# A GNN, LSTM and GNN kernel: LayerNorm statistics over two interleaved graphs, written-out instruction orders, and a part of the last normalization on VectorE

### Which function is being tuned?

```python
# block 1
h = relu(adj @ (x @ Wg0 + bg0));  h = relu(adj @ (h @ Wg1 + bg1))
for p in 1..4:                      # LSTM over windows of p nodes
    last = lstm_last(Wih[p-1], Whh[p-1], bih[p-1], bhh[p-1], windows(h, p))
    h[:, p-1::p] = last
x = layernorm(x + h)                # over the 128 features, eps 1e-5
# block 2
agg = A_hat @ x                     # A_hat: normalized adjacency
h = relu(batchnorm(agg @ W1.T + b1))
out = batchnorm(h @ W2.T + b2)      # statistics over all graphs and nodes
x = layernorm(x + out)
```

### Which lines change?

Three parts. First, `bn_stats` keeps apart the elements at even and at odd places of what it reads. Before, it read one graph's 128 features, and small steps on VectorE joined the two halves of each row. Now it reads two graphs interleaved, 256 elements with a stride of 128 between neighbours, so that even places are one graph and odd places the other; mean and squared sum of each graph are then written directly, three numbers each.

```diff
 def row_stats(t, bn_t, n):
-    for b in range(4):
-        last = ve.bn_stats(bn_t[:, 4 * n + b, :], t[:, b * P:(b + 1) * P])
+    for b in range(0, 4, 2):
+        pair = t[:, b * P:(b + 2) * P].rearrange("p (b d) -> p d b", b=2)
+        last = ve.bn_stats(bn_t[:, 4 * n + b:4 * n + b + 2, :].rearrange("p b s -> p (b s)"), pair)
     return last

-def row_moments(bn_t, comb_t, veps_t, step):
-    mean_e, m2_e, mean_o, m2_o = (bn_t[:, :, n] for n in (1, 2, 4, 5))
...
+def row_veps(bn_t, veps_t):
+    return ve.tensor_scalar(veps_t, bn_t[:, :, 2], 1.0 / P, EPS, ALU.mult, ALU.add)
...
-def row_steps(bn_t, comb_t, veps_t, step):
...
+def row_minus_mean(u, at):
+    ve.tensor_scalar(minus_mean[u][:, at], bn[u][:, at, 1], -1.0, None, ALU.mult)
```

```diff
-def plan_order(halves):
...
+LOOP_CHUNKS = (3, 7)
+ORDER = {
+    "PE": (
+        "f",
+        "f",
...
+        "befoooooffffoooffffeeoffffoooooooffffooeeffffeooobbbbfoeoobbbbffofooooebooeeeeboooooooobooeefooo"
...
```

```diff
+            BY_VECTOR = (1, 3)
...
+            def second_set(u, chunk, done):
+                dve.wait_ge(y_rstd[u], done)
+                for b in range(4):
+                    at = slice(b * P, (b + 1) * P)
+                    last = ve.tensor_scalar(z[:, bass.ds(chunk, 1), 1, at].rearrange("p o n -> p (o n)"),
+                                            row_bank[u][1][:, at], bn[u][:, 4 + b, 1:2], rstd[u][:, 4 + b:5 + b],
+                                            ALU.subtract, ALU.mult)
+                return last
...
             with dve.Fori(1, LAST) as t:
-                for u in range(4):
-                    row_terms(t, u, (t + 1, u))
+                row_terms(t, 0, (t + 1, 0))
+                second_set(3, 8 * t - 1, t).then_inc(y_second[3], 1)
+                row_terms(t, 1, (t + 1, 1))
+                row_terms(t, 2, (t + 1, 2))
+                second_set(1, 8 * t + 3, t + 1).then_inc(y_second[1], 1)
+                row_terms(t, 3, (t + 1, 3))
...
             with act.Fori(1, LAST) as t:
                 for u in range(4):
                     act.wait_ge(y_shift[u], t + 1 + (u == 0))
-                    normed_rows(t, u).then_inc(y_norm[u], 1)
+                    normed_rows(t, u, sets_here(u)).then_inc(y_norm[u], 1)
+                    if u == 1:
+                        act.wait_ge(y_full[0], 2 * t + 3)
+                        activation(scaled[0][:, 1, :], z[:, bass.ds(8 * t + 9, 1), 0, :].rearrange("p o n -> p (o n)"),
+                                   ACT.Identity, bias=small[:, 2:3], scale=small[:, 1:2]).then_inc(y_scaled[1][0], 1)
```

More of the change, by code:

```diff
@@ L149, in back_stage @@
     for n in range(2):
[L150 to L154, removed]
+        ops.append(("DVE", ("back", "stats", n), 2 * vector_us(2 * P), [("back", "residual", n)]))
+    ops.append(("DVE", ("back", "moments"), 0.08, [("back", "stats", 1)]))
+    ops.append(("POOL", ("back", "rstd"), 1.62, [("back", "moments")]))
     for n in range(2):
@@ L197, in count_signals @@
     return total, at
[L201 to L210, removed]
-}
@@ L215 @@
[L215 to L324, removed]
-    ('DVE', 'back', ('back', 'stats', 1)): -0.4,
-    ('DVE', 'back', ('back', 'moments', 0)): -0.3,
-    ('DVE', 'back', ('back', 'moments', 2)): -0.25,
-    ('DVE', 'back', ('back', 'normed', 1)): -0.3,
-    ('ACT', 'back', ('back', 'mixed', 0)): -1.7,
-    ('DVE', 'back', ('back', 'mixed_low', 0)): 1.85,
-    ('PE', 'back', ('back', 'mix', 1, 0)): -0.95,
-    ('PE', 'back', ('back', 'z', 0)): -1.25,
-    ('PE', 'back', ('back', 'z', 1)): -0.2,
-    ('ACT', 'back', ('back', 'z_stored', 1)): -0.75,
-    ('PE', 'back', ('back', 'z', 2)): -0.6,
-    ('ACT', 'back', ('back', 'z_stored', 2)): -0.7,
-    ('DVE', 'back', ('back', 'z_stats', 2)): 0.6,
-    ('PE', 'back', ('back', 'z', 3)): -0.8,
-    ('ACT', 'back', ('back', 'z_stored', 3)): -0.6,
-}
@@ L343, in ahead @@
-def ahead(engine, stream, op, from_last):
-    kind = op[0][0:2] if isinstance(op[0], tuple) else op[0:2]
-    return (AHEAD_OP.get((engine, stream, op), 0) + AHEAD.get((engine, stream), 0) + AHEAD_KIND.get((engine, *kind), 0)
-            + AHEAD_LAST.get((stream, from_last), 0))
-def plan_order(halves):
-    streams = {"front": (lambda q: front_stage(q < FRONT_PAIRED), range(halves)),
-               "even": (lambda q: lstm_stage(), range(0, halves, 2)),
-               "odd": (lambda q: lstm_stage(), range(1, halves, 2)),
-               "back": (lambda q: back_stage(q >= halves - BACK_WIDE), range(halves - 1))}
-    rank = {"front": 0, "back": 1, "even": 2, "odd": 2}
-    engines = ("PE", "ACT", "DVE", "POOL")
-    queue = {(s, e): [(q, *o[1:]) for q in qs for o in stage(q) if o[0] == e]
-             for s, (stage, qs) in streams.items() for e in engines}
-    at = dict.fromkeys(queue, 0)
-    done, free, order = {}, dict.fromkeys(engines, 0.0), {e: [] for e in engines}
-    while True:
-        best = None
-        for e in engines:
-            for s in streams:
-                if at[s, e] >= len(queue[s, e]):
-                    continue
-                q, op, us, after = queue[s, e][at[s, e]]
-                needs = [(q, x) for x in after]
-                needs += [(q - by, x) for by, x in EARLIER.get(op, ()) if q >= by]
-                if (q, op) == (0, ("back", "tokens", 0, 0)):
-                    needs.append((FRONT_PAIRED - 1, ("mix1", "low", 1)))
-                if any(x not in done for x in needs):
-                    continue
-                start = max([free[e]] + [done[x][0] + SIGNAL_US[done[x][1]][e] for x in needs])
-                key = (round(start - ahead(e, s, op, halves - 1 - q), 4), rank[s], q)
-                if best is None or key < best[0]:
-                    best = (key, e, s, q, op, start, us)
-        if best is None:
-            return order
-        _, e, s, q, op, start, us = best
-        free[e] = start + us
-        done[q, op] = free[e], e
-        at[s, e] += 1
-        order[e].append((start, q, op))
@@ L393, in cut_order @@
-def cut_order(halves):
-    order = plan_order(halves)
-    cuts = [t for t, q, op in order["PE"] if op == ("mix0", "product", 0, 0) and q % 2 == 0]
-    chunks = {e: [[(q - 2 * k, op) for t, q, op in ops
-                   if (k == 0 or t >= cuts[k]) and (k + 1 == len(cuts) or t < cuts[k + 1])]
-                  for k in range(len(cuts))] for e, ops in order.items()}
-    runs = [(k0, k1) for k0 in range(1, len(cuts)) for k1 in range(k0 + 1, len(cuts))
-            if all(c[k] == c[k0] for c in chunks.values() for k in range(k0, k1))
-            and all(q + 2 * k0 >= by for c in chunks.values() for q, op in c[k0] for by, _ in EARLIER.get(op, ()))]
-    return chunks, max(runs, key=lambda r: r[1] - r[0])
+LOOP_CHUNKS = (3, 7)
@@ new lines @@
+ORDER = {
+    "PE": (
+        "f",
+        "f",
+        "ffffffffffffffffffffffffeeeffffffffeeeffffffffffffffeeeeeffffooeeeeeeffeeofffoffffooeeefeeefffff"
+        "feeeeffeeefofffffffoeeeeeeeeoffeeoooffoeeeooeooeeeeeffeeffeeooeeeeeefeeeeoooeeoeeeeoeeoeeoooooee"
+        "bbeebbefeooffffoooffffoooooffoffoeeeffffeebbbfbeooofffbbbboooooooobooeeeeefobofooooooboofeefoooo"
+        "ooooboofeeoooebbofoobbeeffffeeeeeeffeeffoeffffoeeeeeeeooeeoffffobbbbeeeffffooooeeffebobbbeeeeeoe"
+        "ebofeeeefbeeeefeebooeeeeeeeebeeooeeebboeeb",
+        "befoooooffffoooffffeeoffffoooooooffffooeeffffeooobbbbfoeoobbbbffofooooebooeeeeboooooooobooeefooo"
+        "ooobooooeeeoooobboofbbeeffffeeeeeefffefeooeffffeeeeeeeffffeeoofoffofeeebbebboooefoobbebbeeeeeoee"
+        "bfofeeeefbeeeefeeboeeeoeeeeebeeooeeebobeeb",
+        "befoooooffffoooffffeoeoffffooooooffffooeefeefoofobfbbbooofooooobbbbooeeebeeooooooeooooebfoffoooo"
+        "oobooofeebeooobbooofbbeeffffeeeeeffeffeeoooffffeeeeeeeeffffeeooffffoeeebbbbeooooeeobbbeboeeeeffb"
+        "eeofeeefeeebeeeeoofbeeeeeeeebeeooeeebbeebboooooefooooffffoooeeeffffooooofffoofbbbebeeooofffoobbb"
+        "bfooooooeoobeeoooeooooobeooeeboooooooobooeeooeobboebbooeeeeeeeeeeeeooobbbbeeooeeeoooooobbbbeeoob"
+        "eeeeeooeoooeoeeeeooooobooeeoooooooobooeeeeeeeebeeoooeeeeeeoeeeeooooooooobbbobooooooooooooooooobb"
+        "bbbbbboobbbb",
+    ),
+    "ACT": (
+        "f",
+        "fffffeeefefeeeefffeeeeoofeeeeefooooffeeeefooeeeeeffooeeeooeeeefeeoooeeeeefooeeeeoeoooeeeeeoooeee"
+        "eeefeofoeooofoeeofeboooofbeooboooeebeooooobeefoooobeooeoeeooooffoo",
+        "eeeeeofoeeeoeeofbeeefoeoobeeeeeboofbeeeeeoboeeebeeooeeeeeeefeofooooeef",
+        "ooofooefooeboobfoooboeoebeooooboeeoboooeeeoooeoofooofoeeeeeofoeeefeeooeefebeooobeeeeeboofbeeeeeb"
+        "ooeeebeeooeeeeeefeefoooooefe",
+        "ooofooeoooofbeoobooeoeebooooobeefoobooeeoboeooeoooffooeeeeeofooeeefeefoeeeebooobeeebeeoofebeeeeb"
+        "ooeeebeeooeeeeeeofeeooofoeeeooooofeboooobfooooobeeooobeooebeoooboeeoooeeooooooeeeeeooooeeebooobe"
+        "eooeebeeooooeeeooobooeeooobooeeeeeoobooeeeeeooooooooooooobboobbbb",
+    ),
+    "DVE": (
+        "f",
+        "f",
```

(173 more changed lines are left out.)

### Where does the old version spend its time?

The page is one execution under the profiler, slowest core; times in us unless marked ns, Lnnn a source line. Parts: engine busy times, 40 slices in busy tenths (PEclk is TensorE's granted clock), DMA queues, the critical chain, the costliest instruction groups (busy, mean ns, idle before and its releaser), DMA issues.

```text
span 797.6 us, 15543 instructions
## 1 busy us (share of the span) xinstructions
PE 776.8 (97%) x4964; PEld 533.7 (67%) x4964; DVE 712.5 (89%) x1817; ACT 600.9 (75%) x1195; POOL 105.5 (13%) x115
## 2 busy tenths in 40 slices
PE   8999999999999999999999999999999989999995
PEld 6666777777767777777777677767776556444542
DVE  4787989999999999999999999999999998788996
ACT  4777777777777777777786878687868765698698
POOL 0000000000000000000000000000000100188595
PEclk9999999999999999999999999999999999999998
DMA  5110001010101010101010101010000000145245
GB/s 202 31 50 1 1 28 54 28 53 28 53 28 54 26 53 26 53 26 53 26 53 26 53 26 53 27 53 26 30 27 28 27 27 28 53 159 165 100 184 211
DMA packets 17694, 44.45 MB, mean 56 GB/s; under 512 B 2032, under 2 KB 3184, under 8 KB 17520
## 3 DMA queue, kind: packets, MB, share of 16 engines
q1 hardware_dynamic: 17504, 43.81, 15.3%
q10 hardware_dynamic: 144, 0.07, 0.0%
HBM read 27.09 MB, written 16.78 MB: 55 GB/s over the span
## 4 chain that ended last, share of the span: by engine, by line
PE 82%; DVE 9%; ACT 5%; issue 2%; DMA 1%; POOL 0%; ACTq 0%; DVEq 0%; POOLq 0%
PE gate_bank L967 15%; PE gate_bank L968 15%; PE gate_bank L982 6%; PE gate_bank L992 6%; PE gate_bank L1045 5%; PE front_bank L877 3%; PE back_bank L921 3%; ACT z L1205 3%; PE front_bank L894 3%; PE front_bank L882 3%; PE front_bank L888 3%; PE gate_bank L951 3%; PE gate_bank L952 3%; PE gate_bank L953 3%; PE gate_bank L975 3%
## 5 line engine op out<-in xcount | busy, mean ns | idle before, releaser
L967 PE MATMUL gate_bank<-h_hi,w_hi 128*128 128x256 f16 (+2 forms) x528 | 162.5, 308 | 4.4 <-DVE h_lo L1430 2.9
L968 PE MATMUL gate_bank<-h_hi,w_lo 128*128 128x256 f16 (+2 forms) x528 | 162.3, 307 | 0.0
L1138 ACT ACTIVATE gate_i<-gate_bank,lstm_bias 128x512 f32<-128x512 f32 (+2 forms) x176 | 99.5, 565 | 62.1 <-PE gate_bank L992 32.6
L1138 ACT ACTIVATE gate_o<-gate_bank,lstm_bias 128x512 f32<-128x512 f32 (+2 forms) x176 | 100.0, 568 | 31.2 <-PE gate_bank L992 20.8
L982 PE MATMUL gate_bank<-h_lo,w_hi 128*128 128x256 f16 (+2 forms) x384 | 116.2, 303 | 0.0
L967 PE MATMUL gate_bank<-s_hi,w_hi 128*128 128x256 f16 (+2 forms) x384 | 113.1, 302 | 0.5 <-DVE s_hi L1427 0.4
L968 PE MATMUL gate_bank<-s_hi,w_lo 128*128 128x256 f16 (+2 forms) x384 | 113.0, 302 | 0.0
L1413 DVE SCALAR_TENSOR_TENSOR gate_f<-gate_o,gate_f 128x512 f32<-128x512 f32 (+2 forms) x176 | 94.8, 538 | 19.7 <-ACT gate_f L1144 18.7
L1144 ACT ACTIVATE gate_f<-cell 128x512 f32<-128x512 f32 (+2 forms) x176 | 89.7, 510 | 28.1 <-DVE cell L1410 14.4
L766 POOL TENSOR_TENSOR rstd<-veps,neg_half 128x8 f32<-128x8 f32 x15 | 26.3, 1751 | 627.6 <-DVE veps L1353 627.6
L1138 ACT ACTIVATE gate_g<-gate_bank,lstm_bias 128x512 f32<-128x512 f32 (+2 forms) x176 | 99.5, 565 | 0.6
(11 more groups left out here) (265 smaller groups left out, 1723.2 us busy)
## 6 DMA issues: line engine op xcount, KB each, us to landing
x_kept<-normed_sb SPq DMA_DIRECT2D x16, 512.0 KB, 2.6
z<-x_kept SPq DMA_DIRECT2D x16, 512.0 KB, 3.7
rows_sb<-in_x SPq DMA_DIRECT2D x15, 512.0 KB, 3.3
x_front<-in_x SPq DMA_DIRECT2D x15, 512.0 KB, 4.2
out<-z SPq DMA_DIRECT2D x15, 512.0 KB, 3.1
z<-in_wr SPq DMA_DIRECT2D x1, 1536.0 KB, 6.6
x_front<-in_x SPq DMA_DIRECT2D x2, 256.0 KB, 3.3
out<-z SPq DMA_DIRECT2D x2, 256.0 KB, 2.6
```

The lines of the kernel that those rows point to most:

```text
L967: mm(dst, w[0], v[0], start=start, stop=False)
L968: mm(dst, w[1], v[0], start=False, stop=False)
L1138: ins = activation(acts[gate][h][:, 0:n], gate_bank[h][bank_of(job, gate)][:, 0:n], ACT.Tanh if gate == "g" else ACT.Sigmoid, bias=lstm_bi ...
```

### How long did it take before?

| what | us |
|---|---|
| times of three runs | 799.28, 800.22, 800.36 (median 800.22) |
| span of the profiled execution, first to last instruction | 797.6 |
| TensorE busy | 776.8 (97%) |
| VectorE busy | 712.5 (89%) |
| ScalarE busy | 600.9 (75%) |
| GpSimd busy | 105.5 (13%) |
| granted TensorE clock, mean | 0.994 of 2.4 GHz |

### Did it help?

New time over old: 1.007, so slower.

The kernel became slower: 806.06 us (median of five, 805.13 to 806.55) against 800.22, a ratio of 1.007 with a 95% interval from 1.0053 to 1.0087. The forecast was 796.0.

A forecast was written before the change was run, and what follows sets the result against it. The prediction took TensorE to bound the kernel up to 674 us, then ScalarE, with VectorE close behind, in the last stage. Terms 1 + 1.2 + 2 = 4.2 us off 800.2 gave 796.0 us, range 792.8 to 799.4.

The forecast's parts named there:

- the full stretch: Main stage from 160 to 400 us, TensorE busy 239.67 of 240: cheaper statistics and permuted orders were to change nothing.
- the end of the main stage alone: Drain of the main stage, one chain left: VectorE sheds about 1 us per eight graphs; 1 us off in all.
- The last eight graphs alone: Between main stage and z products, through VectorE: fewer sum steps and four passes less take 1.2 us off 3.28.
- The last stage: After the second batch norm's power: ScalarE's work drops, VectorE becomes limiter near 2.7 us a unit; 2 us off.
- The steady gain: Within the last stage, before its last four units: at most 0.1 us off each of some ten units.
- The strongest way to the other side: TensorE waits in loop or drain under permuted order, second-set waits add 0.3 us a unit: about 803 us; slower 0.09.

### Why was the prediction wrong?

The main cause of the measured outcome is code loading on VectorE, at the jumps back of the main stage's loop. The change took 68 VectorE instructions from ahead of the loop and 22 from its body, and so moved the body from a place over three blocks of 128 instructions to one over four. At each of three jumps back VectorE then stands 4.3 us while instructions are loaded, and TensorE stands 4.0 to 4.1 us behind it and runs on at 1.2 GHz in place of 2.4 for 3.4 to 5.6 us, which costs another 1.7 to 2.8. With the loop moved back over three blocks by 80 waits at VectorE's start, and nothing else changed, the kernel took 787.2 us and not 806.1: this cause costs 18.9 us. A move by 16 waits, which leaves the body over four blocks, gave 805.4 us. The same trick the other way, 48 waits in the kernel before, cost that kernel 7.8 us. The count of blocks, made from the first two traces, told for each of four kernels built after it whether its loop would load instructions.

The Trainium skill states it on its page "Runtime: NRT & Kernel Launch", in "Instruction fetch mechanics": loading runs ahead only sequentially, and "A taken branch whose target isn't in the current 2-page window forces a DMA fetch of the target page before execution can continue". The traces agree with the mechanism: loads within the loop and 4.3 us of standing VectorE come together and go together. By that page's sizes, 32 KiB in blocks of 16 KiB, a block is of 256 instructions and the window of 512. The blocks here were smaller, packets of 8 KB that lay 130 and 131 program entries apart, and the measurement decides; four of them, as many as VectorE seems to keep, come to the page's 32 KiB.

Point by point:

- "Cheaper statistics do nothing for the full stretch, since no product is removed and the new orders only permute them." This is the step that failed. Its first half held: with the cheaper statistics under the old orders a pass of the loop stayed at 82.4 us. But the full stretch was put at no change at all, as if the loop cost what its operations cost, and nothing asked where its instructions would lie once some were gone. The body before could move by 10 instructions and still lie over three blocks. The stretch from 160 to 400 us went from 0.3 to 8.1 us of TensorE idle time, and the whole loop's place costs 18.9 us.
- It failed in the other direction too. A TensorE that is busy 239.67 of 240 us was read as one that can't be faster. With the loop moved, the new orders took 81.7 us a pass and not 82.4, and were already 4.3 us ahead at the store of the first eight normalized graphs (96.5 against 100.9 us). With the old orders and the cheaper statistics both times stayed (82.4 and 100.8 us). The new orders are worth 9.7 us. Of the 9.0 between the two profiled executions about 4.3 lie ahead of that first store, 3 in the loop's passes and the rest behind it, up to the last eight graphs; the forecast had 1 us, for the end of the main stage alone. Half of it is idle time that TensorE lost (22.6 us in the whole span with the old orders, 18.1 with the new; up to 100 us it is 5.1 and 3.1), the other half is busy time (771.7 and 767.2 us). Why the busy time shrank without the products having changed was not settled; the matmuls' ends in the trace are modelled and can hide short waits.
- The last eight graphs alone: forecast 1.2 us less, measured 0.9 (3.28 to 2.36 us from first statistics to last power). Right in mechanism. The missing 0.3 us lies with GpSimd: its last power starts at 688.24, 0.46 us after the last variance step has ended, as its first power of 1.01 us and a product are still in the way; before, the last power followed the last variance step by 0.08 us.
- The last stage: forecast 2 us less, measured 1.8 (54.8 to 53.0). With ScalarE normalizing again it was 53.6, so the cheaper statistics, with the steps around them that were regrouped, give the larger part. That VectorE becomes the limiter was right. That a unit stays at 2.7 to 2.8 us was not: it takes 2.93 (before, four units took 11.27 us, 2.82 each), since GpSimd's scaling (0.99) and power (1.63) now lie between the statistics and VectorE's own second set, which waits 0.37 us. So the total is in part luck. The steady gain, forecast at up to 1 us, is nothing: the last unit's statistics start 44.6 us behind the second power in both kernels. All of the 1.8 us comes behind that point: 1.2 of them up to the end of the last variance step, and the rest from there to the kernel's end (6.7 us, before 7.3).
- The strongest way to the other side was given as about 803 us, by TensorE waiting in the loop for a result that the old order had ready. TensorE did wait in the loop, but not because of the order: in the same order with the loop moved it did not.
- The sum, term by term: 9.7 us less by the orders (forecast 1), 2.7 less by the statistics and the last stage (forecast 3.2), and 18.9 more by the loop's place (forecast nothing). That is 6.5 us more in all; measured beside each other, the change was 5.8 above the kernel before. The kernel before took 800.2 us there and 799.7 beside the other runs, which is most of the difference.

### What carries over to other kernels?

A change that adds or removes instructions also moves every loop behind them. When a kernel's loops are some hundred instructions long, compare in the traces the instruction packets within the loop and look for waits that "issue" ends right behind the jump back; a few idle waits ahead of the loop are then enough to move it, and here turned a loss of 0.7% into a gain of 1.5%. It should also help to cut a loop where the engine's next operation isn't one that the bound engine is waiting for; no run here shows that by itself. And before an order is called useless because the bound engine is 99.9% busy, compare the length of one pass.
